# Own stage of a fused attention and feed-forward layer: statistics ahead of the gate, turns between V and R, prefix copies first, bias by GpSimd

## The diff under test

- VectorE takes the statistics of chunks 24 to 31 right after the K product of the even iteration (L712), ahead of the gate; before, they came at the iteration's end, behind the scan and the low-rank update.
- TensorE turns the own chunk after V and before R; before, it stood between K and V.
- ScalarE, in the prefix stage, copies turned chunks out of PSUM first, then makes the decay tile, then normalises; before, the order was normalise, decay, copy.
- The bias of groups 0 to 10 is added by GpSimd, in its loop one group later, and not by VectorE; the store of such a group waits for GpSimd.

```diff
             def store(g):
-                e.wait_ge(v_out, g + 1)
+                if g < 11:
+                    e.wait_ge(g_out, g + 1)
+                else:
+                    e.wait_ge(v_out, g - 10)
...
                 proj(bank(6), WK, m, 4 + b).then_inc(p_k, 1)
-                if own_chunk(i) is not None:
-                    turn(own_chunk(i))
                 if i >= 1:
                     e.wait_ge(v_uv, 16 + i)
                 proj(bank(7), WV, m, 4 + b).then_inc(p_v, 1)
+                if own_chunk(i) is not None:
+                    turn(own_chunk(i))
...
                 e.tensor_tensor(x1[:], x1[:], bank(f_bank(g), 2), ALU.add
                                 ).then_inc(v_oa, 1)
+                if g < 11:
+
+                    return
                 e.wait_ge(v_oa, g + 1 if g < 14 else 16)
-                if g == 0:
-                    e.wait_ge(d_bb, 16)
                 e.tensor_tensor(x1[:], x1[:], bb[:], ALU.add).then_inc(v_out, 1)
...
                 e.scalar_tensor_tensor(kp_own(i), e_own(i), 1.0, bank(6),
                                        ALU.min, ALU.mult).then_inc(v_uk, 1)
+                if b <= 1 and m % 2 == 0:
+                    stats(24 + i // 2)
                 if i > done:
                     gate(done)
                     done += 1
...
                 if b == 0:
                     for k in ((0,), (1,), (2,), (3,), (4,), (5,), (6, 7), (8, 9))[m]:
                         low_rank(k)
-                if b <= 1 and m % 2 == 0:
-                    stats(24 + i // 2)
...
             for n in range(NP):
-                if n == 8:
-                    evacuate(15)
-                normalise(8 + n)
+                for c in turns_of(n):
+                    evacuate(c)
                 if n + 2 < NP:
                     decay_prefix(n + 2)
-                if n != 8:
-                    for c in turns_of(n):
-                        evacuate(c)
+                normalise(8 + n)
...
+            def bias(g):
+                e.wait_ge(v_oa, g + 1)
+                if g == 0:
+                    e.wait_ge(d_bb, 16)
+                x1 = x1_of(g)
+                e.tensor_tensor(x1[:], x1[:], bb[:], ALU.add).then_inc(g_out, 1)
...
             for g in range(16):
                 rsqrt_gate(g)
                 rsqrt_second(g)
+                if 1 <= g <= 11:
+                    bias(g - 1)
                 if g < 3:
                     rsqrt_first(29 + g)
```

More of the change, by code:

```diff
@@ L142, in build_nc @@
         g_inv = sem("g_inv")
+        g_out = sem("g_out")
         block = stk.enter_context(nc.Block())
@@ L286, in sync_program @@
                 cols = slice(j * 512, (j + 1) * 512)
-                e.wait_ge(v_out, 16 + j)
+                e.wait_ge(v_out, 5 + j)
                 e.dma_start(out=out_h[15 * 128:16 * 128, cols], in_=x1_of(15)[:, cols]
```

## The computation

```python
h = layernorm(x)                       # no weights, over 1024 features
r, k, v = sigmoid(h @ Wr.T), h @ Wk.T, h @ Wv.T
scale = exp(t * log(sigmoid(decay)))
state = cumsum(k * v / clip(scale, 1e-10), axis=1) * scale
x = x + rmsnorm(r * state) * ln_w @ Wo.T
W = ffn_W + up_aux @ (lora_up @ (lora_down @ down_aux))
x = x + layernorm(x) @ W.T + b
```

## The kernel as it stood

| | before |
|---|---|
| time, median of 3 | 510.08 us (509.37 to 510.10) |
| profiled execution | 509.65 us, its span 507.8 us (cores 505.7 to 507.8) |
| granted TensorE clock, mean of the span | 0.953 on each core |
| TensorE busy | 452.0 us (89%), 2380 matmuls and transposes |
| VectorE busy | 304.6 us (60%) |
| ScalarE busy | 166.2 us (33%) |
| GpSimd busy | 105.5 us (21%) |
| chain that ended last, TensorE's share | 75% |

### One profiled run, no edit

One profiled execution on the slowest core, in us unless ns is written; L12 is line 12 of the kernel. 1 busy time (PEld: TensorE's weight loads), 2 busy tenths in 40 slices (PEclk: granted clock), 3 DMA queues, 4 the chain that ended last, 5 costly groups with the idle time before them and its releaser, 6 DMA issues.

```text
span 507.8 us, 7321 instructions; the slowest of 8 cores (505.7 to 507.8 us)
## 1 busy us (share of the span) xinstructions
PE 452.0 (89%) x2380; PEld 218.0 (43%) x2380; DVE 304.6 (60%) x526; ACT 166.2 (33%) x182; POOL 105.5 (21%) x170
## 2 busy tenths in 40 slices
PE   6699998999976966967969697999999999998996
PEld 2464444444432322323434343444444444444553
DVE  2748554545545645646546473765766776676676
ACT  1785445253344222223141514113113212312141
POOL 1751102466670011010101111010010011101220
PEclk9599999999999888979989898999999999999999
DMA  7999425577844233130102020211221421121114
GB/s 234 206 222 193 127 85 107 121 172 182 186 149 127 78 124 102 66 124 28 56 2 83 1 83 1 84 43 41 85 72 53 124 85 25 58 84 43 43 41 167
DMA packets 15957, 49.59 MB, mean 98 GB/s; under 512 B 2202, under 2 KB 2202, under 8 KB 15920
## 3 DMA queue, kind: packets, MB, share of 16 engines
q1 hardware_dynamic: 9072, 31.51, 19.3%
q0 software_dynamic: 6272, 15.52, 15.0%
q10 hardware_dynamic: 576, 2.10, 1.3%
HBM read 47.32 MB, written 8.39 MB: 110 GB/s over the span
## 4 chain that ended last, share of the span: by engine, by line
PE 75%; DVE 8%; issue 6%; ACT 4%; POOL 3%; DMA 2%; DVEq 0%; ACTq 0%; POOLq 0%; SPq 0%
PE PS L345 46%; PE PS L472 11%; PE PS L492 10%; PE PS L318 4%; ACT lnc L769 2%; PE PS L337 2%; DVE bn L566 2%; DMA XT<-x_pre 2%; DVE bn L567 2%; POOL rs L899 1%; PE PS L454 1%; PE PS L329 1%; POOL nb L902 1%; ACT lnT L777 1%; DVE KP L719 1%
## 5 line engine op out<-in xcount | busy, mean ns | idle before, releaser
L345 PE MATMUL PS<-lnT,WV 128*128 128x512 bf16 x496 | 126.5, 406 | 0.0
L345 PE MATMUL PS<-lnT,WK 128*128 128x512 bf16 x496 | 115.6, 380 | 3.0 <-ACT lnT L777 3.0
L803 ACT ACTIVATE TH<-PS 128x512 f32<-128x512 f32 x32 | 19.1, 598 | 187.8 <-PE PS L345 187.8
L345 PEld LDWEIGHTS PS<-lnT,WV 128*128 128x128 bf16 x496 | 50.5, 104 | 60.3 <-issue 12.8
L345 PEld LDWEIGHTS PS<-lnT,WK 128*128 128x128 bf16 x496 | 47.8, 98 | 62.8 <-issue 6.9
L769 ACT ACTIVATE lnc<-XT,nb,rs 128x1024 bf16<-128x1024 f32 x27 | 33.5, 1240 | 97.0 <-POOL nb L902 97.0
L318 PE MATMUL PS<-ident_t,lnc 128*128 128x128 bf16 x256 | 23.8, 250 | 44.8 <-ACT lnc L769 40.1
L345 PE MATMUL PS<-lnT,WR 128*128 128x512 bf16 x256 | 62.2, 387 | 0.0
L472 PE MATMUL PS<-WO,yT 128*128 128x512 bf16 x256 | 57.9, 379 | 0.0
L492 PE MATMUL PS<-WF,ln2T 128*128 128x512 bf16 x256 | 57.7, 379 | 0.0
L719 DVE TENSOR_TENSOR KP<-KP,PS 128x512 f32<-128x512 f32 x32 | 22.0, 687 | 56.9 <-PE PS L345 56.7
(11 more groups left out here) (98 smaller groups left out, 431.5 us busy)
## 6 DMA issues: line engine op xcount, KB each, us to landing
XT<-x_own SPq DMA_DIRECT2D x18, 512.0 KB, 5.8
XR<-x_own SPq DMA_DIRECT2D x14, 512.0 KB, 3.9
out<-X SPq DMA_DIRECT2D x14, 512.0 KB, 2.7
XT<-x_pre SPq DMA_DIRECT2D x10, 512.0 KB, 8.6
X<-WfT POOLq DMA_DIRECT2D x8, 512.0 KB, 3.9
WK<-WkT POOLq DMA_DIRECT2D x8, 256.0 KB, 14.4
WV<-WvT POOLq DMA_DIRECT2D x8, 256.0 KB, 16.3
WR<-WrT POOLq DMA_DIRECT2D x8, 256.0 KB, 5.2
```

The lines of the kernel that those rows point to most:

```text
L345: ins = e.matmul(psum, W[:, m * 1024 + kc * 128: m * 1024 + (kc + 1) * 128], lnT[:, o:o + 512], start=(kc == 0), stop=(kc == 7))
L803: e.activation(out=TH[i % 2][:], in_=bank(0), func=AF.Tanh, scale=0.5).then_inc(a_th, 1)
```

## On the chip

The kernel now needs 10.3% less time.

The kernel after took 458.05 us (median of 4 runs, 457.90 to 458.31) against 510.09 us before. The ratio is 0.8975, with a 95% interval of 0.8951 to 0.9000: 52 us, or 10.2%, faster. The forecast was 462 us with a range of 455 to 473.

The account below looks back on a forecast made before the run. The prediction took TensorE to bound the kernel, with waits before own-chunk turns in b = 0 and 1. Savings of 22 (b = 0), 18 (b = 1), 6 (prefix copies) and 2 us (first pairs) sum to 48: 462 us, range 455 to 473.

Parts of the forecast that it names:

- the statistics' old place: Own stage: statistics stand behind scan and low-rank update, so the chain to the turn hangs behind V; about 4 us earlier.
- the turn's place: Own stage, b = 0 and 1: the turn comes one projection (1.73 us) later, so the normalised chunk should be there.
- The slow clock behind each wait: TensorE after each wait: V and R of an odd iteration took 5.65 us against 3.46, granted clock 0.84.
- For b = 1: Own stage, b = 1: a pair of iterations falls from 24.0 to about 19.4 us; four pairs save 18 us.
- For b = 0: Own stage, b = 0: a pair of iterations falls from 18.1 to 12.7 us; four pairs save 22 us.
- the first iterations: First pairs of iterations: being shorter, they may give 2 us more.
- The prefix copies: Prefix stage: they remove a single wait of 3.0 us and some smaller ones, 6 us with the slow clock behind them.
- The bias: Its move to GpSimd takes 1.2 us per pair from VectorE, not the bound from b = 2 on: no saving.
- The feared other side: GpSimd holds factors of chunks 30 and 31, VectorE's b = 0 chain grows, TensorE waits for V's bank: about 512 us; slower: 0.02.

## Review

### Why the prediction was right

**The main cause.** Of the 52 us, 45.6 were saved because TensorE hardly waits any more, in each of eight pairs of iterations, for the chunk that it is about to transpose. Taking the statistics ahead of gate, scan and low-rank update, and turning the chunk one projection later, saved these 45.6 us with nothing else changed (464.5 against 510.1 us). The order of ScalarE's work in the prefix stage brought the rest. TensorE's waits for normalised chunks fell from 40.1 to 8.4 us over the kernel, and in the own stage's stretch from 150 us to the last own turn from 34.4 to 2.4.

**Which of the two moves.** The forecast held the statistics' old place for the root and the turn's place for the smaller part. With the statistics moved alone the kernel took 477.7 us, with the turn moved alone 491.1. The second run showed the old chain intact, with one more projection running beside it. In b = 0 early statistics are nearly enough; in b = 1 they leave waits of 2.3 to 3.0 us, and the later turn covers all but 0.6 to 1.2 of them. Each alone saved 32.4 and 19.0 us, so the two overlap by 5.8.

**The slow clock behind each wait.** The forecast counted slow matmuls after each wait as part of the gain: 5.65 us for V and R where 3.46 is the full rate. With zeros multiplied in the kernel before during each of the eight waits, and the chunk coming as late as before, the kernel took 495.7 us. So the matmuls at half clock behind these waits cost 14.4 us, which leaves about 31 of the 45.6 for the waits themselves. The traces agree: the waits for own chunks are 32.0 us shorter with both moves (34.4 to 2.4), and two new waits for VectorE take back 1.8.

**The sum, term by term.** The forecast took the saving of one pair of iterations in each block four times, and added the prefix stage: 48 us. For b = 1 it gave 19.4 us a pair and 18 saved; a pair takes 19.4 and 18.3 were saved (the first pair, which has no feed-forward product yet, is shorter both before and after). For b = 0 it gave 12.7 us a pair and 22 saved; a pair takes 12.09 and 27.1 were saved. This is the term that was mis-sized: its saving was put 5 us too low, by two faults. The 12.7 allowed half a microsecond for VectorE, which in fact fills 84% of this stretch without once holding TensorE up in the pairs up to i = 6. And one pair of 18.1 us stood for all four, while b = 0 took 75.2 us before, 18.8 per pair; the last pair, in the iterations with two low-rank updates each, took 20.9. The saving of the prefix stage and the first iterations was put 1.3 us too high (8 for 6.7), so that 462 came out 4 us above 458. The cause and the term of b = 1 were right; that 462 came as near as 4 us is in small part luck, as the two errors went opposite ways.

**The prefix copies.** The forecast gave them 6 us, with 2 more for the first iterations. Together 6.7 were measured. Before, ScalarE began to copy the last of the chunks turned in this stage 5.9 us after its transpose had begun, since it first waited for the statistics of the next chunk; TensorE waited 3.0 us for that copy, and then ran its first own products partly at half clock (K and V in 2.35 and 2.74 us, where 1.89 is the full rate). With the copy first it begins 0.8 us after the transpose does, and K of i = 0 has no wait.

**The bias.** The forecast gave the move of the bias from VectorE to GpSimd no time, and so it was: with the bias back on VectorE the kernel took 457.85 against 458.05 us. The three waits for chunks that are left in b = 1 are 1.2, 0.6 and 0.6 us with the bias on either engine, and from b = 2 on TensorE waits just once, 1.5 us near the end, before as after.

**The feared other side.** The forecast named one way to a slow result, about 512 us: that GpSimd would hold the factors of late chunks behind the bias and that TensorE would wait for V's bank instead. It did not set the time. All that the trace of after has of it is one wait of 1.2 us for VectorE's multiply by V of i = 8. The bias did not cause it: the kernel with the two moves alone and the one with the bias back on VectorE have the same wait, 1.3 us in each, and one more for K's bank before it, 0.5 and 0.7 us. The iterations now follow so fast that a weight load of the low-rank update is needed before it has landed (5.8 us from issue to landing in the chain of after); VectorE waited for it once, 1.9 us, and TensorE behind it. That chain was read from the trace, and no run took it away.

### What to carry to other kernels

Where an in-order engine makes a small input for another (statistics for a transpose), put it as soon as its data is there, not at the end of the iteration: what stands ahead of it in program order is part of the consumer's wait, though no data ties them. Where TensorE is the one that waits, such a wait has two parts, the idle time and the matmuls at half clock behind it; here the second was a third of what both moves saved (14.4 of 45.6 us). Then give the consumer the latest place that its own users allow, and leave an engine's load alone where it isn't the last to arrive: 1.2 us per group off VectorE bought nothing.

### What the runs showed of the hardware

**The clock fell behind waits of 2 to 3 us too, but not behind each of them.** With only the turn moved, the granted clock was 0.91 from 150 to 210 us, where the waits before turns were 2.6 and 2.7 us and the one at the entry of the own stage 3.0. Two turns of its b = 1 (seven of the second batch's eight matmuls are in the trace):

```profile
228.46 0.61 PE L318 MATMUL PS<-ident_t,lnc 128*128 128x128 bf16 x8 [1.97 <-ACT lnc L769]
228.91 2.97 PE L345 MATMUL PS<-lnT,WR 128*128 128x512 bf16 x8
...
248.12 0.61 PE L318 MATMUL PS<-ident_t,lnc 128*128 128x128 bf16 x8 [3.12 <-ACT lnc L769]
248.78 1.67 PE L345 MATMUL PS<-lnT,WR 128*128 128x512 bf16 x7
```

R ran partly at the half level behind a wait of 1.97 us (granted clock 0.80 from 226 to 232 us) and at the full one behind 3.12 (1.00 from 248 to 252). With only the statistics moved, V took 3.32 us behind a wait of 2.94 and 2.98 behind one of 3.01, but 1.89, the full rate, behind 2.35 and 2.34. The same wait of 3.0 us at the entry of the own stage was followed by K in 1.89 us with the statistics moved, 2.35 with the turn moved and 2.85 with both. So the length of the last wait alone does not tell whether the matmuls behind it are slow, and no run here shows what does. Waits of 0.6 to 1.2 us left the granted clock at 1.00 in the kernel after. The Trainium skill, in "TensorE: Matmul & The Clock Gate", section "What's actually happening", says that a gate passes all or half of the pulses according to how busy the engine has been. These traces agree as far as they go, with eight matmuls at 1.73 us a batch in full flow and, in the own stage, slower batches only behind waits.

**A tiny GpSimd instruction took as long as VectorE's scan beside it.** In the kernel after, two instances of GpSimd's shift (one value per partition), the second beside a scan:

```profile
215.78 0.27 POOL L926 TENSOR_SCALAR nb<-mv,rs 128x1 f32<-128x1 f32 x1 [0.17 <-POOL rs L923]
...
218.26 1.28 POOL L904 TENSOR_SCALAR nb<-mv,rs 128x1 f32<-128x1 f32 x1 [0.17 <-POOL rs L901]
218.27 1.28 DVE L733 TENSOR_TENSOR_SCAN STA<-dec,carry,KP 128x512 f32<-128x512 f32 x1 [0.17 <-DVE KP L726]
```

The same instruction form takes 0.27 us beside VectorE's statistics, which read one tile, and 1.28 next to a scan of 1.28, which reads two (`dec` and `KP`), and both end together; it was so in each of the pairs of b = 1 whose shift met a scan. Early statistics bring the two side by side, and in the pair shown ScalarE, free, waited 0.5 us for it before it normalised the chunk. The Trainium skill, in "SBUF — State Buffer", section "SBUF: two separate sides", says that a VectorE instruction with two inputs in SBUF and a GpSimd instruction that reads SBUF contend for one pair of ports, and that whichever starts first has it for the whole instruction. The length of the shift agrees. The order does not show: the records have the shift start 0.01 us ahead of the scan and yet wait for it. No run here took the scan away.
